# Attention and routed experts on one core: first group loaded alone, late splits moved to other engines, the last three expert tiles added by products

## The diff under test

1. The transfers of batch 0's rows are issued in two pieces: the first group's channels (32 of 128) and then the others. The high parts of the keys are issued by GpSimd's queue. A second copy of the weights (`WTf`) and of the bias (`bqkf`) has its columns in the order that this needs.
2. The splits of batches 2 and 3, so far all on VectorE, are shared: the rest on GpSimd, the mid part on ScalarE, the low part on VectorE. The copy of the projection weights goes to ScalarE.
3. The gates of every batch are computed on GpSimd, the scatters of rows stand at other places between the masks, and placing rows is cut in two. The queries' and keys' part loads and the stores of the maxima have another order on SyncE.
4. The results of the last three expert tiles are not scattered. VectorE builds for each a table (row of the tile by token: 1 where the row is that token's) and TensorE adds `table.T @ ys` for the last batch in PSUM. Rows of `chosen_scratch` of the last batch are cleared first. `chosen_scratch` holds its tokens in another order, so that a partition's four rows lie together.
5. At the end GpSimd adds some of the results of batches 1 and 2; the adds, norms and stores of the last two batches are cut otherwise.

```diff
+    ADDED = 3
+    FIRST_ADDED = ET - ADDED
-    chosen = chosen_scratch.rearrange("(j t p) c -> j p t c", j=2, p=P)
+    chosen = chosen_scratch.rearrange("(j b p t) c -> j b p t c", j=2, b=B, p=P)
...
+        FIRST_CHANNELS = HQ * D
+        PIECES = ((0, 1, 0, FIRST_CHANNELS), (1, QPB, FIRST_CHANNELS, P))
+        KEYS_HIGH = sum(part == 0 for part in K_PARTS)
+        def first_rows(eng, s, part, piece, loaded):
+            g0, g1, n0, n1 = PIECES[piece]
+            for e in range(PRODUCTS):
+                if (Q_PARTS, K_PARTS)[s][e] == part:
+                    eng.dma_start((Qs, Ks)[s][e:P:BLOCK, g0:g1].rearrange("p g c t -> p (g c t)"),
+                                  parts[0][n0:n1, s, part, :]).then_inc(loaded, 16)
...
 # SyncE
-            load_parts(0, 0)
-            sp.wait_ge(low_out[1], 1)
-            stack_rows(sp, 0, 1, 1)
-            stack_rows(sp, 0, 1, 2)
+            sp.wait_ge(cleared[0], 1)
+            for part, out_ in enumerate((high_out, mid_out, low_out)):
+                sp.wait_ge(out_[0], 1)
+                first_rows(sp, 0, part, 0, first_loaded)
+            for part, out_ in enumerate((mid_out, low_out)):
+                sp.wait_ge(out_[1], 1)
+                first_rows(sp, 1, 1 + part, 0, first_loaded)
+            for part in range(PARTS):
+                first_rows(sp, 0, part, 1, stacks_loaded[0])
+            for part in range(1, PARTS):
+                first_rows(sp, 1, part, 1, stacks_loaded[0])
             load_parts(1, 0)
+            store_maxrows(0)
             load_parts(1, 1)
-            store_maxrows(0)
             store_maxrows(1)
...
             for r in range(RING):
-                sp.wait_ge(y_scattered[r], 16 * len(range(r, ET, RING)))
-            sp.sem_inc(rows_done, 1)
+                sp.wait_ge(y_scattered[r], 16 * len(range(r, FIRST_ADDED, RING)))
             for j in range(2):
-                sp.dma_start(back(B - 1, j, 0, TB // 2), chosen[j, :, (B - 1) * TB:B * TB - TB // 2, :]).then_inc(back_loaded[B - 1], 16)
+                sp.dma_start(back(B - 1, j), chosen[j, B - 1]).then_inc(back_loaded[B - 1], 16)
...
 # GpSimd
+            pool.wait_ge(high_out[1], 1)
+            for piece in range(2):
+                first_rows(pool, 1, 0, piece, keys_loaded[piece])
+            def late_rests(n):
+                b, s = 2 + n // 2, n % 2
+                pool.wait_ge(qk_out, n + 1)
+                pool.tensor_tensor(qk[:, b - 2, s, :], qk[:, b - 2, s, :], parts[b][:, s, 0, :], ALU.subtract).then_inc(late_rest, 1)
+            def gates(b):
...
+                pool.tensor_scalar(gap[:, :], egap[:, :], 1.0, None, ALU.add).then_inc(gate_chain, 1)
+                pool.wait_ge(gate_chain, 2 * b + 1)
+                pool.tensor_tensor(first, gap[:, :], minus_one[:, :], ALU.pow).then_inc(gate_chain, 1)
+                pool.wait_ge(gate_chain, 2 * b + 2)
+                pool.tensor_tensor(second, first, egap[:, :], ALU.mult).then_inc(gates_done, 1)
...
-            for j in range(scattered_results, ET):
+            for j in range(scattered_results, FIRST_ADDED):
                 scatter_results(j)
+            add_result(B - 3, 0)
+            add_result(B - 2, 0)
+            last_deviation(0, 0, 0, TB)
+            add_result(B - 2, 1)
...
 # ScalarE
-            act.wait_ge(high_out[1], 1)
-            stack_rows(act, 0, 1, 0)
+            act.activation(WPT[:, :], pvo[:, 0:C], ACT.Copy).then_inc(proj_weights, 1)
+            def copy_mid(n):
+                b, s = 2 + n // 2, n % 2
+                act.wait_ge(late_rest, n + 1)
+                act.activation(parts[b][:, s, 1, :], qk[:, b - 2, s, :], ACT.Copy).then_inc(late_mid, 1)
...
 # VectorE
+            def late_lows(n):
+                b, s = 2 + n // 2, n % 2
+                dve.wait_ge(late_mid, n + 1)
+                dve.tensor_tensor(parts[b][:, s, 2, :], qk[:, b - 2, s, :], parts[b][:, s, 1, :], ALU.subtract).then_inc(low_out[s], 1)
...
-                    if u == 3 and g < 4:
-                        if g >= 1:
-                            dve.wait_ge(low_out[(g - 1) % 2], 2 + (g + 1) // 2)
-                        split(2 + g // 2, g % 2, late_rest)
+                    if u == 3 and 1 <= g <= 4:
+                        late_lows(g - 1)
...
+            def mark_targets(n):
+                dve.tensor_scalar(targets[:, n, :], token_no[:, :], target[:, n:n + 1], None, ALU.is_equal).then_inc(targets_ready, 1)
...
+            dve.wait_ge(back_loaded[0], 32)
+            for j in range(2):
+                add_result(0, j)
+            last_statistics(0)
+            dve.wait_ge(shared_adds, 1)
+            add_result(1, 1)
+            last_statistics(1)
+            dve.wait_ge(shared_adds, 3)
+            dve.wait_ge(stats_ready, B + 2)
+            last_statistics(2)
+            shift(0)
+            dve.wait_ge(back_loaded[B - 1], 32)
+            for j in range(2):
+                add_result(B - 1, j)
+            shift(1)
+            add_last(0, 0, TB // 2)
+            shift(2)
+            add_last(1, TB // 2, TB)
+            normed_half(0, 0, TB // 2)
+            normed_half(1, TB // 2, TB)
...
 # TensorE
-                pe.wait_ge(y_done, g)
-                count_before(b)
             def last_step(g, b):
...
                 scores_k(g, 1)
+                pe.wait_ge(y_done, g - 1)
+                count_before(b)
...
+            def add_to_tokens(n):
+                pe.wait_ge(targets_ready, n + 1)
+                pe.wait_ge(ys_ready, FIRST_ADDED + n + 1)
+                for t in range(TB):
+                    last = pe.matmul(added_bank(t, t + 1), targets[:, n, t * P:(t + 1) * P], ys[:, FIRST_ADDED + n, :],
+                                     start=(n == 0 and t % 2 == 0), stop=(n == ADDED - 1), skip_group_check=True)
+                    if n == ADDED - 1 and t % 2 == 1:
+                        last.then_inc(added_full, 1)
...
+                if s >= FIRST_ADDED + 2:
+                    add_to_tokens(s - FIRST_ADDED - 2)
```

More of the change, by code:

```diff
@@ L401, in _ @@
                 sp.dma_start(X[:, b * TB:(b + 1) * TB, :], x_tiles[:, b * TB:(b + 1) * TB, :]).then_inc(x_loaded[b], 16)
+                if b == 1:
+                    for s in range(2):
+                        for _, _, n0, n1 in PIECES:
+                            sp.dma_start(bqkf[n0:n1, s:s + 1], b_attn[s * C + n0:s * C + n1].rearrange("(g a d) -> a d g", a=2, d=D),
+                                         allow_slow_non_contiguous=True).then_inc(bqkf_loaded, 16)
             def load_parts(b, s):
@@ L448, in _ @@
                     load_expert(g - 6)
+                if g == 6 + E:
+                    sp.wait_ge(lists_ready, 1)
+                    for j in range(2):
+                        for t in range(0, TB, 2):
+                            sp.dma_start(chosen[j, B - 1, :, t:t + 2], fill[:, :, 0:C]).then_inc(results_cleared, 16)
             def first_row(j):
@@ L631, in scatter_rows @@
                     pool.wait_ge(numbered, b + 1)
+                    pool.wait_ge(gates_done, b + 1)
                 pool.indirect_dma_start(rows_scratch, bass.IndirectOffsetOnAxis(place[:, b % 2, j, t:t + 1], 0),
                                         rows[:, b % 2, j, t, :], None).then_inc(scattered[b], 16)
+            def gates(b):
+                first, second = (rows[:, b % 2, j, :, C + 1] for j in range(2))
+                if b < B - 1:
+                    pool.wait_ge(egap_ready, b + 1)
+                else:
+                    pool.wait_ge(gap_ready, B)
+                    pool.tensor_tensor(egap[:, :], euler[:, :], gap[:, :], ALU.pow).then_inc(egap_ready, 1)
+                    pool.wait_ge(egap_ready, B)
+                pool.tensor_scalar(gap[:, :], egap[:, :], 1.0, None, ALU.add).then_inc(gate_chain, 1)
[3 more added lines that the diff above has]
+                pool.tensor_tensor(second, first, egap[:, :], ALU.mult).then_inc(gates_done, 1)
             def first_step(g):
@@ L686, in fourth_step @@
                 select(g, 0)
+                if g < 4:
+                    late_rests(3)
                 if g >= 4:
-                    scatter_rows(g // 4 - 1, 0)
-                    scatter_rows(g // 4 - 1, 1)
+                    gates(g // 4 - 1)
                 select(g, 1)
@@ L712, in _ @@
                     fourth_step(4 * b + 3)
-            add_bias(B - 1)
             scatter_rows(B - 3, 6)
             scatter_rows(B - 3, 7)
+            gates(B - 2)
             scatter_rows(B - 2, 0)
+            add_bias(B - 1)
             pool.wait_ge(exp_done, NU * (G - 1) + 3)
@@ L736, in scatter_results @@
                                         oob_is_err=False).then_inc(y_scattered[ring], 16)
[L739 to L749, removed]
             inverse_deviation(B - 1)
@@ L756, in _ @@
                 scatter_results(j)
-            last_gates()
+            gates(B - 1)
             for j in range(FIRST_RESULTS - 2, FIRST_RESULTS):
                 scatter_results(j)
```

(95 more changed lines are left out.)

120 lines of the change are left out of this document (80 added, 40 removed).

## The computation

```python
def reference(x, ...):                       # x: 4 batches x 512 tokens x 128 channels, 16 heads of 8
    qkv = lora_linear(x, w_attn, b_attn, la_attn, lb_attn)
    att = softmax(where(causal, q @ k.T / sqrt(8), -inf))
    x = layernorm(x + lora_linear(att @ v, w_proj, b_proj, la_proj, lb_proj))
    scores = x @ router_w                    # 8 experts
    routing_weights, routing_idx = top_k(softmax(scores), 2)   # weights made to sum to one
    y = sum over the two chosen experts e of
        weight[e] * ((silu(x @ gate_proj[e]) * (x @ up_proj[e])) @ down_proj[e])   # F = 352
    return layernorm(x + y)
```

## Where the time went without the edit

| | |
|---|---|
| time, median of 3 runs | 287.28 us (286.45 to 287.72) |
| the profiled execution: its own time | 284.93 us |
| its span in the trace | 283.1 us |
| granted TensorE clock, mean | 0.965 |
| TensorE (PE) busy | 234.1 us, 83% |
| VectorE (DVE) busy | 216.0 us, 76% |
| ScalarE (ACT) busy | 160.6 us, 57% |
| GpSimd (POOL) busy | 174.9 us, 62% |
| chain that ended last | PE 51%, DVE 17%, ACT 7%, SPq 7% |

### Its profile

One profiled execution on the slowest core, in us unless ns is written; L12 is line 12 of the kernel. 1 busy time (PEld: TensorE's weight loads), 2 busy tenths in 40 slices (PEclk: granted clock), 3 DMA queues, 4 the chain that ended last, 5 costly groups with the idle time before them and its releaser, 6 DMA issues.

```text
span 283.1 us, 8276 instructions
## 1 busy us (share of the span) xinstructions
PE 234.1 (83%) x2881; PEld 151.0 (53%) x2881; DVE 216.0 (76%) x565; ACT 160.6 (57%) x276; POOL 174.9 (62%) x310
## 2 busy tenths in 40 slices
PE   4948768988999899998898999897997999999200
PEld 3525322332444334343243439897987999999100
DVE  6467989999798987989679876757884666665870
ACT  3761577776877677875678885442432444344180
POOL 7826836576453876738868745667774665554760
PEclk9997999999999999999999999999999999999855
DMA  6466222344022143320330023121443333135052
GB/s 166 114 184 181 54 57 77 102 114 113 4 61 60 44 108 92 97 78 25 107 92 21 23 54 90 39 60 31 149 135 95 97 94 86 32 91 159 3 150 73
DMA packets 33608, 24.17 MB, mean 85 GB/s; under 512 B 6420, under 2 KB 32503, under 8 KB 33544
## 3 DMA queue, kind: packets, MB, share of 16 engines
q1 hardware_dynamic: 28784, 18.15, 23.8%
q0 software_dynamic: 2624, 4.47, 5.1%
q10 hardware_dynamic: 2160, 1.02, 1.4%
HBM read 10.56 MB, written 6.80 MB: 61 GB/s over the span
## 4 chain that ended last, share of the span: by engine, by line
PE 51%; DVE 17%; ACT 7%; SPq 7%; issue 6%; DMA 4%; POOL 4%; ACTq 1%; DVEq 1%; POOLq 0%
PE slot L1706 13%; DVE negm L1028 10%; PE pvo L1458 8%; PE pvo L1715 7%; PE slot L1438 5%; ACT Pt L891 4%; PE slot L1419 4%; PE slot L1414 3%; SPq L374 3%; PE misc L1466 2%; POOL rows_scratch L632 2%; SPq L476 1%; PE misc L1696 1%; PE misc L1478 1%; DMA Ks<-chosen_scratch 1%
## 5 line engine op out<-in xcount | busy, mean ns | idle before, releaser
L1028 DVE TENSOR_REDUCE negm<-slot 128x2 f32<-128x1024 f32 (+7 forms) x128 | 90.2, 752 | 17.0 <-PE slot L1419 16.0
L891 ACT ACTIVATE Pt<-slot 128x1024 f32<-128x1024 f32 (+1 forms) x96 | 80.4, 881 | 27.3 <-PE slot L1438 27.3
L1706 PE MATMUL slot<-Pt 128*128 128x128 f32 (+1 forms) x468 | 58.7, 275 | 0.9 <-DVE Pt L1261 0.8
L734 POOL DMA_INDIRECT chosen_scratch<-Ks,Qs x39 | 40.4, 1035 | 27.6 <-ACT Ks L942 21.3
L606 POOL TENSOR_SCALAR_AFFINE_SELECT Pt<-Pt 128x512 f32<-128x512 f32 x56 | 35.8, 648 | 32.1 <-ACT Pt L891 32.0
L1706 PEld LDWEIGHTS slot<-Pt 128*128 128x128 f32 (+1 forms) x468 | 54.0, 182 | 1.8 <-issue 1.5
L1458 PE MATMUL pvo<-Pt,V 128*9 128x128 f32 (+3 forms) x512 | 46.3, 435 | 2.0 <-POOL Pt L606 2.0
L632 POOL DMA_INDIRECT rows_scratch<-rows,place x32 | 32.2, 1007 | 16.8 <-issue 6.0
L1438 PE MATMUL slot<-Qs,Ks 64*128 64x512 bf16 (+3 forms) x256 | 31.4, 302 | 6.1 <-DVE negm L1028 5.9
L1261 DVE COPY Pt<-GUW 128x704 f32 x39 | 21.9, 560 | 16.6 <-issue 15.6
L1715 PE MATMUL pvo<-DW,Pt 128*128 (+1 forms) x234 | 33.0, 277 | 1.2 <-ACT Ks L942 0.7
(11 more groups left out here) (228 smaller groups left out, 321.6 us busy)
## 6 DMA issues: line engine op xcount, KB each, us to landing
Qs<-rows_scratch SPq DMA_DIRECT2D x39, 65.0 KB, 1.9
Qs<-early SPq DMA_DIRECT2D x12, 128.0 KB, 2.9
Qs<-DW SPq DMA_DIRECT2D x12, 128.0 KB, 2.4
Ks<-DW SPq DMA_DIRECT2D x12, 128.0 KB, 2.4
GUW<-in_L_ffn_gate_proj_dram SPq DMA_DIRECT2D x8, 176.0 KB
GUW<-in_L_ffn_up_proj_dram SPq DMA_DIRECT2D x8, 176.0 KB
Ks<-early SPq DMA_DIRECT2D x9, 128.0 KB, 2.7
rows_scratch<-fill SPq DMA_DIRECT2D x8, 130.0 KB
```

Source lines behind the costliest of these rows:

```text
L734: pool.indirect_dma_start(chosen_scratch, bass.IndirectOffsetOnAxis(xg[:, j, C:C + 1].bitcast(U32), 0), ys[:, j, :], None, bounds_check=2 ...
L891: act.activation(p_view(g % 2, kb)[:, h0:h0 + heads, :].rearrange("p (c a) q -> p a c q", a=2), t_view(u, k_slot(g, u)), ACT.Exp, scale=SC ...
L1028: last = dve.tensor_reduce(negm[:, g % 2, :, i], s_view(q_slot(g, u), i, at), AX_X, ALU.max, negate=True)
L1706: last = pe.matmul(slot[two][0:fn, w * T + k * P:w * T + (k + 1) * P], GU_now[:, two, w, f0:f0 + fn], xgT[:, two, :], start=True, stop=True)
```

## Forecast, written ahead of the run

VectorE was taken to pace attention steps up to about 70 us, TensorE later ones, transfers and short operations both ends. Gains 2 + 3 + 1.5 + 1 = 7.5 us turn 287.3 into 279.8 us, range 275.5 to 284.0.

## Timing with the edit

Change in run time: +0.69%.

| | before | after |
|---|---|---|
| time, median of 26 runs each | 287.20 us (283.74 to 291.56) | 288.70 us (286.32 to 292.40) |
| ratio after to before, 95% interval | | 1.0069 [1.0045, 1.0093] |
| profiled execution: own time, span | 284.93, 283.1 us | 289.13, 287.2 us |
| VectorE, ScalarE, GpSimd busy | 216.0, 160.6, 174.9 us | 212.2, 162.7, 189.4 us |
| TensorE busy | 234.1 us | 241.4 us |

The changed kernel is slower by 0.7%. The medians take all runs and a ratio compares fast runs alone, so a ratio can differ by some tenths of a percent from the quotient of the two medians beside it. The two traces differ by 4.1 us, the medians by 1.5.

A forecast was written before the change was run, and what follows sets the result against it.

The forecast's parts named there:

- the middle: Middle of the kernel: gates leave VectorE, scatters are spread, the counting product moves behind other products; 1.5 us gain.
- Splits: VectorE-paced attention steps: four times VectorE drops 0.61 + 0.44 us to GpSimd and ScalarE; 3 us gain.
- Start: Before the first score product (21.56 us): first group's quarter of bytes issued first, key high parts to GpSimd; 2 us.
- End: After the last results land (271.68 us): last scatter and load go, norms end about 275.7, not 276.76; 1 us.
- The way to the other side: GpSimd becomes the pace through four subtractions and a gate chain per batch, VectorE waits: 290 us; slower had 0.04.

## Review

### Why the prediction was wrong

Marks below are times of events in the traces; "group n" is the end of ScalarE's copy of the row maxima of attention group n, of which there are 16.

The kernel was forecast at 279.8 us, 7.5 us faster, and came out 0.7% slower. The main cause is the counting product of the third batch, which the change takes out of the end of the next-to-last attention step and puts into the middle of the last one. With only this move made in the old kernel it took 290.1 us beside 286.75 (ratio 1.0071 [1.0022, 1.0120]), and with only this move taken back in the changed kernel 285.9 us beside 286.75 (ratio 0.9954 [0.9907, 1.0002], against 1.0069 [1.0045, 1.0093] with it). By these ratios the move costs 2.0 us in the old kernel and 3.3 us in the changed one.

- **The step that failed: the middle, put at a gain of 1.5 us.** The forecast has the product, seven short instructions of TensorE, "move behind other products" and counts that as part of a gain. It didn't ask who waits for its result. VectorE builds the tables of the expert tiles from it, 5 to 6 us of short dependent operations with one normalisation of attention results among them, and behind them it copies the first expert's weights. In the old kernel this copy began at 169.55 us and TensorE started the first tile at 170.75, right behind attention: there was hardly any slack. In the changed kernel VectorE waited 2.23 us for the product, its tables ran beside GpSimd's bias add, the copy began at 172.62, and TensorE idled from 171.13 to 173.50, 2.4 us. From the last attention products to the first tile's result 4.92 us became 8.74. The three traces with the product in the last step have 8.1 to 9.0 us here, and the five with it in the earlier step 4.9 to 5.4.
- **The clock made it worse,** by some 1.2 us. Behind that idle stretch the granted clock was 0.50 (1.2 GHz), and the first tile's twelve products took 2.79 us instead of 1.56; the old kernel with only the product moved shows 2.78. The Trainium skill, "TensorE: Matmul & The Clock Gate", section "What's actually happening", says that the clock has two rates, 1.2 and 2.4 GHz, and depends on how busy the engine has lately been. This trace agrees, with 0.50 granted at 173.40 to 176.60 us, and 1.00 in the same stretch with the product put back.
- **The rest of the middle** (gates on GpSimd, scatters spread), part of the same 1.5 us, gave nothing: from the maxima of group 7 to those of group 16 it is 79.42 us before and 79.41 after. VectorE's shorter work there was not on the path.
- **Splits, put at 3 us: right in direction, too large by the marks.** VectorE drops 0.61 + 0.44 us of each split, but waits 0.78 us there for the mid part that ScalarE makes behind an exponential, so that a step with such a split goes from 8.3 to 8.0 us. Only the first of the steps, whose low part now falls into the next one, goes down to 7.3, as the forecast had it for all four. The steps that VectorE paces lost 2.1 us from group 2 to group 6, and one later step gained 0.83: 1.3 us are kept. With only the splits shared in the old kernel the ratio was 0.9899 [0.9829, 0.9969], a gain of 0.9 to 4.9 us, which does not rule the 3 us out.
- **Start, put at 2 us: won at the first product, lost at the second group's.** From the first copied high part to the first score product it is 10.5 to 12.8 us in the five traces with the old start and 9.1 to 9.7 in the three with the new one, so the forecast's 2 us are there. (Between the traces before and after only 0.88 us show, since the high part was copied at 11.60 us instead of 10.57; with the old start this time lies anywhere from 10.57 to 12.15.) What the forecast left out are the loads of the other groups, nine more issues of SyncE, until 25.28 us in the changed kernel. The second group's first product waits 1.7 to 2.4 us in the traces with the new start. It came at 27.06 where before shows 27.23. With the product put back and the start undone in the changed kernel the ratio to the old one was 0.9893 [0.9809, 0.9977], against 0.9954 [0.9907, 1.0002] with the product put back and the new start kept: no gain that can be measured.
- **End, put at 1 us: 0.7 us.** From the last tile's result to the last norm it is 11.36 us in all five traces of kernels with the new end, and 11.97 to 12.04 in the three with the old one. The load is gone, but VectorE waits 1.17 us for GpSimd's third add and 0.65 us for the last root. Up to the end of the span 0.30 of the 0.68 us was given back in this pair of traces.
- **The way to the other side** was named wrongly. It put 290 us on GpSimd as the pace of the attention steps. The time came near to that, but the attention steps did not get longer: from group 2's maxima to group 16's it is 120.61 us after and 121.86 before, and the loss stood behind the attention.

The sum by these marks, 3.8 us for the product, -1.3 for the splits, -0.7 for the end and 0 for start and middle, is 1.8 us; the medians differ by 1.5 us.

### What to carry to other kernels

A short product is dear when a long chain of another engine waits for its result: before it is moved, follow the result to its last reader and ask what that reader holds up at the border of two stages. Work taken off the pacing engine gives back only what its new supplier does not make it wait for, so the reader should stand well behind the new producer. A first piece that is loaded sooner is worth something only if the second piece is there when the first is used up.

### What the runs showed of the hardware

The granted clock fell behind idle stretches of TensorE of 2.37 us (changed kernel, ahead of the first tile) and of 1.48 us (old kernel with only the counting product moved). It fell too where there was no such stretch: in the changed kernel with the product put back it was 0.50 from 36 to 40 us, after 4 us in which TensorE had been busy for 2.42. The old kernel was busy for 2.45 us in the same stretch and kept 1.00 behind it. Windows view of the former: stretch, its length, busy time of PE, PEld, DVE, ACT and POOL, granted clock, DMA share, GB/s (at 0.50 each product takes longer, which is part of the 3.71 us of busy time in the second row):

```profile
32.00:36.00 4.00, 2.42 (x34) 1.08 (x32) 3.17 (x6) 2.19 (x4) 1.86 (x6) 1.00 0.39 89
36.00:40.00 4.00, 3.71 (x46) 1.10 (x42) 3.00 (x5) 3.13 (x5) 2.16 (x3) 0.50 0.48 129
```

In that trace the stretch from group 2's maxima to group 6's took 32.86 us, and 32.83 in the one with the bias add back too, whose clock fell at the same place. The four traces of kernels with shared splits that had the full clock there took 31.29 to 31.32. This is a part of the spread between executions, and the reason why single traces do not settle what the start is worth.

An issue of SyncE takes about 0.6 us both for rows from 128 partitions (128 KB) and for rows from 32 (32 KB). Among the first nine of the large ones a single issue held the queue for 2.93 us in the old kernel; in the changed kernel none of the first nine, of the small ones, took over 0.62.

VectorE's small operations lengthen while GpSimd adds: one on 128x64 elements took 0.54 us beside the bias add and 0.22 without it, and two adds on 128x512 took 2.06 us beside GpSimd's add and 1.41 without.
